# Mixing factors and the doubled half-size chunk moved from VectorE to GpSimd in a two-layer mixture-of-experts kernel

## The chip, the cores and the metric

The kernel runs on one core of a Trainium2 chip. The metric is the device time of one execution in microseconds; the times below are of separate executions. A core has five engines with queues of their own: TensorE (PE in the profile), VectorE (DVE), ScalarE (ACT), GpSimd (POOL) and SyncE (SP), which here only issues transfers. They meet through semaphores: an instruction raises one when it is done, and another engine's queue stops at a wait until it is raised.

## The reference

x is 4 batches of 512 rows with 512 columns. Two layers are added to it, each scaled by the hyperbolic tangent of a gate:

```python
x = x + tanh(g_xattn) * L0_xattn(layernorm(x), ids, ctx)       # each row by the one of 4 experts that its token id names
x = x + tanh(g_ffn)   * L0_ffn(layernorm(x), gate_W, W1, b1, W2, b2)

def L0_ffn(x, gate_W, W1, b1, W2, b2):
    gate_probs = softmax(x.mean(axis=1) @ gate_W.T)             # one choice for each batch, 6 experts
    topk_vals, topk_idx = top_k(gate_probs, 2)
    topk_vals = topk_vals / topk_vals.sum(-1, keepdims=True)
    h = gelu(x @ W1[topk_idx] + b1[topk_idx])                   # 352 hidden columns for each expert
    eo = h @ W2[topk_idx] + b2[topk_idx]
    return sum over the two experts of topk_vals * eo
```

Everything is float32.

## The kernel before

**Precision.** Every float32 operand is split into a high and a low part (`_hi`, `_lo`), each of a shorter type that TensorE multiplies fast. A product of two operands is three matmuls: high by low, high by high, low by high (L1311 to L1313, in `split_product`). ScalarE mostly makes the high part (`split_high`, L1194, for weights), VectorE the low part by subtraction (`split_low`, L928 to L937).

**First layer.** Until about 135 us the rows run in 19 tiles of 128, sorted by expert; GpSimd gathers them, takes the power that makes the inverse deviation (L544) and scatters the results to memory (L545), from where the second layer reads them again as 4 batches (`load_x1`). Beside the last tiles the first batch of the second layer is prepared.

**Second layer.** For each batch b: the two chosen experts have 704 hidden columns together, which are cut in six chunks of up to 128: three for s = 0, three for s = 1, and the last of s = 1 has half the size (64 rows, `LW`). TensorE makes the hidden chunks (`hidden`), ScalarE takes the GELU (`gelu_of`, L1201), VectorE multiplies by the mixing factor of the chunk's expert and splits the result (`weigh`, L978 and L979), and TensorE multiplies with the second weights (`output`). The order in `output` for s = 1 is chunk 0, then the half-size one (L1522, L1523), then chunk 1. TensorE waits for the weighing of a chunk by `a2_ready`.

**The half-size chunk.** Its hidden block is computed in both halves of the partitions. ScalarE copies one half out (L1211), VectorE adds it to the other (`fold`, L953), ScalarE takes the GELU into `act_last` (L1213). `weigh_last` then writes three things: the high part in the lower 64 partitions of `a2_hi` (L966), the weighted values whole in the lower 64 of `a2_lo` (L967), and the low part in the upper 64 of `a2_hi` (L968). The upper 64 partitions of `a2_lo` hold the mixing factors that bring in the second bias; `fill_bias` (L957) writes them. One product then does the work of several.

**The choice of experts.** GpSimd raises e to the logits less their largest (`exponents`, L589). On VectorE `scale_logits` makes these logits (L896 to L898), `choose` normalises and takes the two largest (L902 to L906) and raises `gate_ready`; `mixing` divides by their sum, multiplies by the gate and makes the bias factors (L910 to L920). SyncE waits for `gate_ready` in `load_experts`, reads the two expert numbers and issues the weights' transfers; ScalarE waits for it at the head of a batch and reads the numbers for its biases.

**Order.** Each engine's order is written out by hand, in `batch(b, more)` for the second layer. While batch b runs, the rows of b + 1 are normalised, turned and split, and those of b + 2 are taken apart in 16-bit words (`part_words`, L1173), turned by transfers and joined again (L622 on GpSimd, L1181 on ScalarE). GpSimd also rounds part of the second weights (`round_w2`, L613). VectorE's queue in batch 0 holds `weigh(0,1,0)`, `choose(1)`, `fold`, `fill_bias`, and later `mixing(1)`; in the next two batches `choose`, `mixing`, `weigh`, `fill_bias`, `fold`. `mixing(0)` and then the first weight split stand behind the last tile of the first layer.

## Time and profile before

| | us |
|---|---|
| median of 3 executions | 278.41 |
| lowest and highest | 277.38, 278.42 |
| the profiled execution's own time | 275.83 |
| its span in the profile | 273.9 |
| TensorE busy in the span | 264.5 (97%) |
| VectorE, ScalarE, GpSimd busy | 221.9, 145.5, 90.8 |

The profile is of one execution and lists each instruction with its start, its length and the idle time of its engine before it. The granted clock of TensorE was 0.999 of full speed over the span. A span on GpSimd is rough.

### The profile page before, as it was taken

The page shows a single profiled execution, that of the slowest core. Times are in us where ns is not written, and L with a number is a line of the kernel's source. Part 1 is how long each engine was busy: PE and PEld are TensorE (multiplying, and loading weights), DVE is VectorE, ACT ScalarE, POOL GpSimd, SP SyncE. Part 2 cuts the span into 40 slices and gives each one's busy share as a digit, 9 for nine tenths or more (in the row PEclk, how much of TensorE's full clock was granted, in tenths as well). Part 3 has the DMA queues.
Part 4 walks back from the last instruction along what each step waited for, and adds up shares of the span by engine and source line. Part 5 has one row for each costly group of instructions (what it writes and reads, how often), then busy time and mean ns, then how long its engine had stood idle before and what let it go on. Part 6 is the DMA issues. An engine that isn't in the chain of part 4 may idle for free.

```text
span 273.9 us, 4397 instructions
## 1 busy us (share of the span) xinstructions
PE 264.5 (97%) x1320; PEld 216.0 (79%) x1320; DVE 221.9 (81%) x512; ACT 145.5 (53%) x213; POOL 90.8 (33%) x124
## 2 busy tenths in 40 slices
PE   7999999999999999999899999979999999999995
PEld 6888888878888888888688877758778887788783
DVE  8898988888888799788797589799799787778074
ACT  4835322367777667755547133878177852544120
POOL 5565156556656566334243030031102210000000
PEclk9999999999999999999999999999999999999999
DMA  6870035275666986342961624997099603950004
GB/s 206 302 263 2 2 112 157 80 139 133 139 146 151 216 188 124 77 110 56 304 207 50 210 89 134 306 226 233 7 289 251 211 0 107 309 183 0 0 0 156
DMA packets 45282, 40.25 MB, mean 147 GB/s; under 512 B 25256, under 2 KB 33710, under 8 KB 45260
## 3 DMA queue, kind: packets, MB, share of 16 engines
q1 hardware_dynamic: 42048, 29.83, 41.5%
q0 software_dynamic: 3040, 9.98, 12.5%
q8 instruction: 12, 0.20, 0.3%
q10 hardware_dynamic: 172, 0.15, 0.2%
q14 instruction: 10, 0.08, 0.1%
HBM read 25.52 MB, written 9.19 MB: 127 GB/s over the span
## 4 chain that ended last, share of the span: by engine, by line
PE 69%; DVE 11%; issue 6%; DMA 4%; ACT 4%; POOL 2%; SPq 1%; ACTq 1%; POOLq 1%; DVEq 0%
PE bank L1337 38%; PE bank L1311 7%; PE bank L1313 7%; PE bank L1312 7%; PE bank L1328 3%; DMA raw_ctx<-in_ctx 2%; DMA w_raw<-in_L_ffn_W 2%; PE bank L1389 2%; POOL expo L589 1%; PE bank L1319 1%; PE bank L1522 1%; DVE ctx_lo L880 1%; PE bank L1523 1%; DVE x_even L987 1%; DVE ctx_hi L978 1%
## 5 line engine op out<-in xcount | busy, mean ns | idle before, releaser
L1311 PE MATMUL bank<-w_lo,ctx_hi 128*128 128x512 f32 x80 | 31.2, 391 | 0.3 <-DVE ctx_lo L979 0.3
L1313 PE MATMUL bank<-w_hi,ctx_lo 128*128 128x512 f32 x80 | 31.2, 390 | 0.0
L1312 PE MATMUL bank<-w_hi,ctx_hi 128*128 128x512 f32 x80 | 31.2, 390 | 0.0
L1201 ACT ACTIVATE act<-bank,tables 128x512 f32<-128x512 f32 x16 | 11.0, 688 | 33.2 <-PE bank L1313 32.3
L1311 PE MATMUL bank<-ctx_lo,w_hi 128*128 128x512 f32 x60 | 23.8, 397 | 1.4 <-ACT act L1201 1.1
L1194 ACT ACTIVATE w_hi<-w_raw 128x512 fp32r<-128x512 f32 (+3 forms) x22 | 21.0, 977 | 7.5 <-DMA w_raw<-in_L_ffn_W 7.5
L1337 PE MATMUL bank<-ctx_hi,hT_hi 128*128 (+1 forms) x80 | 23.4, 414 | 0.1
L1312 PE MATMUL bank<-ctx_hi,w_hi 128*128 128x512 f32 x60 | 23.4, 391 | 0.0
L1313 PE MATMUL bank<-ctx_hi,w_lo 128*128 128x512 f32 x60 | 23.4, 390 | 0.0
L1077 ACT ACTIVATE aT_hi<-bank 128x512 fp32r<-128x512 f32 x18 | 10.8, 598 | 23.6 <-PE bank L1328 23.6
L545 POOL DMA_INDIRECT x_scratch<-x_ring,put_rows x17 | 21.3, 1251 | 4.8 <-POOL x_ring L544 4.0
L533 POOL DMA_INDIRECT x_ring<-in_x,get_rows x17 | 17.0, 999 | 14.2 <-DVE put_rows L716 9.3
L1337 PE MATMUL bank<-ctx_lo,hT_hi 128*128 (+1 forms) x80 | 21.6, 392 | 0.0
L1337 PE MATMUL bank<-ctx_hi,hT_lo 128*128 (+1 forms) x80 | 21.6, 392 | 0.0
L1337 PE MATMUL bank<-ctx_hi,aT_hi 128*128 (+1 forms) x72 | 19.9, 398 | 0.0
L1337 PE MATMUL bank<-ctx_hi,aT_lo 128*128 (+1 forms) x72 | 19.6, 392 | 0.0
L544 POOL TENSOR_TENSOR x_ring<-x_ring,half 128x1 f32<-128x1 f32 x17 | 13.2, 779 | 19.0 <-DVE x_ring L740 18.9
L928 DVE TENSOR_TENSOR w_lo<-w_raw,w_hi 128x512 fp32r<-128x512 f32 (+2 forms) x16 | 17.1, 1087 | 3.0 <-ACT w_hi L1194 2.9
L1337 PE MATMUL bank<-ctx_lo,aT_hi 128*128 (+1 forms) x72 | 19.3, 390 | 0.0
L1311 PEld LDWEIGHTS bank<-w_lo,ctx_hi 128*128 128x128 f32 x80 | 15.0, 188 | 4.1 <-issue 0.7
L1128 ACT ACTIVATE row_words<-h 128x1024 uint16<-128x1024 uint16 x12 | 12.7, 1058 | 9.7 <-DVE h L750 9.7
L1337 PEld LDWEIGHTS bank<-ctx_lo,hT_hi 128*128 128x128 f32 x80 | 15.0, 188 | 3.5
(235 smaller groups left out, 636.1 us busy)
## 6 DMA issues: line engine op xcount, KB each, us to landing
raw_ctx<-in_ctx SPq DMA_DIRECT2D x4, 1024.0 KB, 7.6
w_raw<-in_L_ffn_W SPq DMA_DIRECT2D x8, 512.0 KB, 4.8
x_even<-x_scratch SPq DMA_DIRECT2D x8, 257.0 KB, 4.7
w_raw<-in_L_ffn_W SPq DMA_DIRECT2D x8, 256.0 KB, 4.1
w_raw<-in_L_ffn_W SPq DMA_DIRECT2D x4, 448.0 KB, 3.5
out<-x_even SPq DMA_DIRECT2D x7, 256.0 KB, 2.3
w_raw<-in_L_ffn_W SPq DMA_DIRECT2D x4, 384.0 KB, 6.3
x_odd<-x_scratch SPq DMA_DIRECT2D x4, 257.0 KB, 3.5
```

The costliest lines, as they stand in the source:

```text
L533: pool.indirect_dma_start(ring_place(r, 0, D), None, x_rows, bass.IndirectOffsetOnAxis(get_rows[:, j:j + 1], 0)).then_inc(gathered[r], 16)
L544: chain.run(pool.tensor_tensor(deviation, deviation, half[:, 0:1], ALU.pow), apart=True)
L545: pool.indirect_dma_start(x1_rows, bass.IndirectOffsetOnAxis(put_rows[:, j:j + 1], 0), ring_place(r, 0, DS), None).then_inc(scattered[r], 16)
L928: dve.tensor_tensor(part_of(lo, piece), part_of(raw, piece), part_of(hi, piece).bitcast(FP32), ALU.subtract).then_inc(lo_done[s], 1)
L1077: sc.activation(aT_hi[:, :, :].rearrange("p k t -> p (k t)"), aT_ps[:, :], ACT.Copy).then_inc(aT_hi_done, 1)
L1128: sc.activation(row_words[:, j % 2], h[:, :].bitcast(U16).rearrange("p (d g) -> p g d", g=2), ACT.Copy).then_inc(row_words_made, 1)
L1194: sc.activation(part_of(w_hi[s], piece, s), part_of(w_raw[s], piece, s), ACT.Copy).then_inc(hi_done[s], 1)
L1201: sc.activation(act[:, c % 2, :], hid_ps[k % 2][:, :], ACT.Gelu, bias=b1_of(s, c, slice(0, P), chosen[s])).then_inc(gelu_done, 1)
L1311: pe.matmul(dst, s_hi, m_lo, start=first, stop=False)
L1312: pe.matmul(dst, s_hi, m_hi, start=False, stop=False)
L1313: return pe.matmul(dst, s_lo, m_hi, start=False, stop=last)
L1337: return pe.matmul(dst[:, :], src[:, k, :], weights[:, bass.ds(e * (KD * F1) + k * F1, F1)], start=first, stop=last)
```

## The change

GpSimd takes over `mixing` for all batches: eleven operations, with a power of -1 in place of the reciprocal and three new masks (`sides`) in place of copies that stop at a partition. It also writes the whole of `a2_lo` for the half-size chunk in one operation over 128 partitions (`double_last`): GELU output times a factor that is zero in the upper half, plus a bias that is zero in the lower half. VectorE's `fill_bias` and the doubled rows in `weigh_last` go. TensorE waits for `last_doubled` besides `a2_ready`; VectorE waits for `mix_ready` ahead of a batch's first weighing.

Around it: the softmax is not normalised, since only the ratio of two exponentials counts, and the scaling of the logits is one operation shorter. `choose(1)` stands ahead of `weigh(0,1,0)`. The first weight split of batch 0 stands ahead of the last split of its rows. In batch 0 the next batch's third split stands behind `finish`. ScalarE reads the next batch's expert numbers right behind its last GELU, and takes the next batch's first GELU ahead of the last words pass. SyncE reads the second expert number behind its first transfer.

```diff
@@ load_experts (SyncE)
-                chosen = [sp.value_load(top_idx[0:1, s:s + 1], min_val=0, max_val=NE - 1) for s in range(2)]
-                one, two = chosen
+                one = sp.value_load(top_idx[0:1, 0:1], min_val=0, max_val=NE - 1)
...
                 sp.dma_start(part_of(first, 0), w1_cols(one, 0, P)).then_inc(w1_here[0], 16)
+                two = sp.value_load(top_idx[0:1, 1:2], min_val=0, max_val=NE - 1)
@@ GpSimd
+            pool.memset(inverse[:, :], -1.0).then_inc(inverse_made, 1)
...
+            pool.tensor_scalar(sides[:, 0:1], part[:, 0:1], float(MA), None, ALU.is_lt).then_inc(masks_made, 1)
+            pool.tensor_scalar(sides[:, 1:2], part[:, 0:1], float(MA), None, ALU.is_ge).then_inc(masks_made, 1)
+            pool.tensor_scalar(sides[:, 2:3], part[:, 0:1], float(LW), None, ALU.is_lt).then_inc(masks_made, 1)
...
+            def mixing(b):
+
+                at = (b % 2) * 4
+                wait_apart(pool, gate_ready, b + 1, waited)
+                run(pool.tensor_tensor(tsum[:, :], top[:, 0:1], top[:, 1:2], ALU.add))
+                run(pool.tensor_tensor(tinv[:, :], tsum[:, :], inverse[:, :], ALU.pow))
+                run(pool.tensor_scalar(mix[:, at:at + 2], top[:, 0:2], tinv[:, 0:1], tg[:, 1:2], ALU.mult, ALU.mult))
+                run(pool.tensor_copy(mix1[:, 0:2].bitcast(FP32R), mix[:, at:at + 2]))
+                run(pool.tensor_tensor(mix1[:, 2:4], mix[:, at:at + 2], mix1[:, 0:2], ALU.subtract))
+                run(pool.tensor_tensor(bias_mix[:, :], mix1[:, :], bias_mask[:, :], ALU.mult))
+                run(pool.tensor_tensor(bias_mix[:, 0:2], bias_mix[:, 0:2], bias_mix[:, 2:4], ALU.add))
+                run(pool.tensor_tensor(bias_of[:, b % 2:b % 2 + 1], bias_mix[:, 0:1], bias_mix[:, 1:2], ALU.add))
+                run(pool.tensor_tensor(mix1[:, 0:2], mix[:, at:at + 2], sides[:, 0:2], ALU.mult))
+                run(pool.tensor_tensor(mix[:, at + 3:at + 4], mix[:, at + 1:at + 2], sides[:, 2:3], ALU.mult))
+                pool.tensor_tensor(mix[:, at + 2:at + 3], mix1[:, 0:1], mix1[:, 1:2], ALU.add).then_inc(mix_ready, 1)
+
+            def double_last(b):
+
+                wait_pair(pool, b, 0)
+                pool.wait_ge(gelu_done, (2 * b + 1) * FC + ORDER[1].index(FC - 1) + 2)
+                pool.tensor_scalar(a2_lo[:, FC - 1, :], act_last[:, :], mix[:, (b % 2) * 4 + 3:(b % 2) * 4 + 4],
+                                   bias_of[:, b % 2:b % 2 + 1], ALU.mult, ALU.add).then_inc(last_doubled, 1)
...
+                if j == PREP + 4:
+                    pool.wait_ge(masks_made, 10)
+                    pool.wait_ge(tg_done, 1)
+                    mixing(0)
...
                 exponents(b + 1)
+                double_last(b)
+                mixing(b + 1)
+            double_last(B - 1)
@@ VectorE
             def scale_logits(b):
                 dve.wait_ge(logit_done, b + 1)
-                run(dve.tensor_scalar(logit[:, :], t_ps[0][:, 0:NE], 1.0 / S, None, ALU.mult))
-                run(dve.tensor_reduce(neg_max[:, :], logit[:, :], AX_X, ALU.max, negate=True))
-                dve.tensor_scalar(logit[:, :], logit[:, :], neg_max[:, 0:1], None, ALU.add).then_inc(neg_max_ready, 1)
+                run(dve.tensor_reduce(neg_max[:, :], t_ps[0][:, 0:NE], AX_X, ALU.max, negate=True))
+                dve.tensor_scalar(logit[:, :], t_ps[0][:, 0:NE], neg_max[:, 0:1], 1.0 / S, ALU.add, ALU.mult).then_inc(neg_max_ready, 1)
 
             def choose(b):
+                at_least(dve, mix_ready, b)
                 dve.wait_ge(expo_done, b + 1)
-                run(dve.tensor_reduce(esum[:, :], expo[:, :], AX_X, ALU.add))
-                run(dve.reciprocal(einv[:, :], esum[:, :]))
-                run(dve.tensor_scalar(prob[:, 0:NE], expo[:, :], einv[:, 0:1], None, ALU.mult), apart=True)
-                run(dve.max(top[:, :], prob[:, :]), apart=True)
-                dve.max_index(top_idx[:, :], top[:, :], prob[:, :]).then_inc(gate_ready, 1)
+                run(dve.max(top[:, :], expo[:, :]), apart=True)
+                dve.max_index(top_idx[:, :], top[:, :], expo[:, :]).then_inc(gate_ready, 1)
-
-            def mixing(b):
...
-            def fill_bias(b):
...
                 run(dve.tensor_scalar(a2_hi[0:LW, c, :], src, w, None, ALU.mult))
-                dve.tensor_scalar(a2_lo[0:LW, c, :], src, w, None, ALU.mult)
                 dve.scalar_tensor_tensor(a2_hi[LW:P, c, :], src, w, a2_hi[0:LW, c, :].bitcast(FP32),
                                          ALU.mult, ALU.subtract).then_inc(a2_ready, 1)
...
+                if j == TILES - 1:
+                    split_low(0, 0, 0)
                 if PREP + 3 <= j:
                     ffn_h_low(0, o_ps, [j - PREP - 3])
...
                 if j == TILES - 1:
-                    mixing(0)
-                    split_low(0, 0, 0)
                     split_low(0, 0, 1)
...
             def batch(b, more):
                 joined_ahead = by_dma(b + 1)
+                dve.wait_ge(mix_ready, b + 1)
                 weigh(b, 0, 0)
...
                 if b > 0:
                     if more:
                         choose(b + 1)
-                        mixing(b + 1)
                     weigh(b, 1, 0)
-                    fill_bias(b)
                     fold(b)
                 else:
+                    choose(b + 1)
                     weigh(b, 1, 0)
-                    choose(b + 1)
                     fold(b)
-                    fill_bias(b)
...
-                if b == 0:
-                    mixing(1)
-                if more:
-                    for piece in range(len(PARTS)):
-                        split_low(b + 1, 0, piece)
-                finish(b)
+                if more:
+                    split_low(b + 1, 0, 0)
+                    split_low(b + 1, 0, 1)
+                    if b > 0:
+                        split_low(b + 1, 0, 2)
+                finish(b)
+                if b == 0:
+                    split_low(b + 1, 0, 2)
@@ ScalarE
-                bring_tables(ACT.Gelu)
...
-                gelu_of(b, 0, 0, chosen)
                 split_high(b, 1, 0)
...
+                at_least(sc, last_doubled, b)
                 gelu_of(b, 0, 2, chosen)
...
                 if more:
+                    following = experts_of(b + 1)
                     split_high(b + 1, 0, 0)
                     split_high(b + 1, 0, 1)
                     if by_dma(b + 2):
                         part_words(b + 2, range(0, TT // 2))
                     split_high(b + 1, 0, 2)
                     if by_dma(b + 2):
-                        part_words(b + 2, range(TT // 2, TT))
+                        part_words(b + 2, [2])
+                    gelu_of(b + 1, 0, 0, following)
+                    if by_dma(b + 2):
+                        part_words(b + 2, [3])
+                    return following
@@ output (TensorE)
                     pe.wait_ge(a2_ready, (2 * b + s) * FC + ORDER[s].index(c) + 2)
+                    if s == 1 and c == FC - 1:
+                        pe.wait_ge(last_doubled, b + 1)
```

## Rows read from the trace of the kernel before

**Rows 1.** The page's first part: busy time, share of the span, instructions.

```profile
PE 264.5 (97%) x1320; PEld 216.0 (79%) x1320; DVE 221.9 (81%) x512; ACT 145.5 (53%) x213; POOL 90.8 (33%) x124
```

**Rows 2.** Timeline, end of the first layer: start, length, engine, line, operation, idle before.

```profile
134.19 0.15 DVE L910 TENSOR_TENSOR tsum<-top 128x1 f32<-128x1 f32 x1
...
136.80 0.47 PE L1311 MATMUL bank<-h2T_lo,w_hi 128*128 128x512 f32 x1 [1.31 <-issue]
...
140.33 0.57 POOL L544 TENSOR_TENSOR x_ring<-x_ring,half 128x1 f32<-128x1 f32 x1 [6.42 <-DVE x_ring L740]
```

**Rows 3.** Timeline, second half of batch 0.

```profile
161.79 1.22 DVE L937 TENSOR_TENSOR w_lo<-w_raw,w_hi 128x1024 fp32r<-128x1024 f32 x1
...
161.97 2.26 POOL L589 TENSOR_TENSOR expo<-euler,logit 128x6 f32<-128x6 f32 x1 [15.80 <-DVE logit L898]
...
162.93 0.48 DVE L978 TENSOR_SCALAR ctx_hi<-act,mix 128x512 fp32r<-128x512 f32 x1
...
165.21 0.16 DVE L906 FIND_INDEX8 top_idx<-top,prob 128x8 uint32<-128x8 f32 x1
...
165.74 0.39 PE L1311 MATMUL bank<-w_lo,ctx_hi 128*128 128x512 f32 x1
...
166.08 0.72 ACT L1213 ACTIVATE act_last<-act,tables 64x512 f32<-64x512 f32 x1 [1.18 <-DVE act L953]
...
167.95 0.74 DVE L968 SCALAR_TENSOR_TENSOR ctx_hi<-act_last,mix,ctx_hi 64x512 fp32r<-64x512 f32 x1
...
168.84 0.47 PE L1522 MATMUL bank<-w_hi,ctx_hi 128*128 128x512 f32 x1 [0.22 <-DVE ctx_hi L968]
```

**Rows 4.** Timeline, start of batch 1, TensorE and ScalarE.

```profile
173.90 0.47 PE L1311 MATMUL bank<-ctx_lo,w_hi 128*128 128x512 f32 x1 [0.23 <-issue]
...
176.31 1.99 ACT L1173 ACTIVATE words<-h 128x1024 uint16<-128x1024 uint16 x2
...
179.98 0.69 ACT L1201 ACTIVATE act<-bank,tables 128x512 f32<-128x512 f32 x1 [1.59 <-PE bank L1313]
...
180.72 0.51 PE L1311 MATMUL bank<-ctx_lo,w_hi 128*128 128x512 f32 x1 [1.13 <-ACT act L1201]
...
184.06 0.47 PE L1311 MATMUL bank<-w_lo,ctx_hi 128*128 128x512 f32 x1 [0.29 <-DVE ctx_lo L979]
```

**Rows 5.** Timeline of the same stretch, GpSimd's cast and what runs beside it.

```profile
180.01 1.47 POOL L613 CAST w_hi<-w_raw 128x1536 fp32r<-128x1536 f32 x1 [15.78 <-DMA w_raw<-in_L_ffn_W]
...
180.56 1.36 ACT L1194 ACTIVATE w_hi<-w_raw 128x512 fp32r<-128x512 f32 x2
180.70 1.06 DVE L978 TENSOR_SCALAR ctx_hi<-act,mix 128x512 fp32r<-128x512 f32 x1
```

**Rows 6.** GpSimd's groups by line: busy us, mean ns of one, idle before.

```profile
L530 POOL TENSOR_SCALAR w_raw<-col_h,w_raw 128x128 f16<-128x128 f16 x3 | 2.0, 669 | 2.4 <-DVE w_raw L694 2.4
...
L571 POOL TENSOR_SCALAR w_raw<-w_raw,ntile,shift 128x16 f32<-128x16 f32 x4 | 1.7, 422 | 0.4
```

**Rows 7.** Timeline, second halves of batch 1 and of batch 2.

```profile
195.79 0.69 ACT L1201 ACTIVATE act<-bank,tables 128x512 f32<-128x512 f32 x1 [4.82 <-PE bank L1313]
...
198.21 0.75 DVE L979 SCALAR_TENSOR_TENSOR ctx_lo<-act,mix,ctx_hi 128x512 fp32r<-128x512 f32 x1
...
200.52 0.72 ACT L1213 ACTIVATE act_last<-act,tables 64x512 f32<-64x512 f32 x1 [0.85 <-DVE act L953]
...
203.18 0.47 PE L1522 MATMUL bank<-w_hi,ctx_hi 128*128 128x512 f32 x1 [0.27 <-DVE ctx_hi L968]
...
227.89 0.69 ACT L1201 ACTIVATE act<-bank,tables 128x512 f32<-128x512 f32 x1 [4.98 <-PE bank L1313]
...
229.48 0.49 DVE L978 TENSOR_SCALAR ctx_hi<-act,mix 128x512 fp32r<-128x512 f32 x1
...
234.98 0.47 PE L1522 MATMUL bank<-w_hi,ctx_hi 128*128 128x512 f32 x1 [0.26 <-DVE ctx_hi L968]
```

**Rows 8.** Timeline, batch 2, TensorE's weight load for the logits of batch 3.

```profile
224.16 0.30 PEld L1478 LDWEIGHTS bank<-gate_sums,ones 128*128 128x128 f32 x2 [0.29 <-issue]
```

More of the change, by code:

```diff
@@ L315, in flamingo_kernel @@
         neg_max = sb("neg_max", [P, 1])
-        expo = sb("expo", [P, NE])
-        esum = sb("esum", [P, 1])
-        einv = sb("einv", [P, 1])
+        expo = sb("expo", [P, 8])
         euler = sb("euler", [P, NE])
-        prob = sb("prob", [P, 8])
         top = sb("top", [P, 8])
@@ L324, in flamingo_kernel @@
         tinv = sb("tinv", [P, 1])
+        inverse = sb("inverse", [P, 1])
+        sides = sb("sides", [P, 3])
         mix1 = sb("mix1", [P, 4])
-        mix = sb("mix", [P, 2 * 3])
+        mix = sb("mix", [P, 2 * 4])
         ids_here, gates_here, gw_here = sem("ids_here"), sem("gates_here"), sem("gw_here")
@@ L354, in flamingo_kernel @@
         expo_done, gate_ready = sem("expo_done"), sem("gate_ready")
+        mix_ready, last_doubled, inverse_made = sem("mix_ready"), sem("last_doubled"), sem("inverse_made")
         gate_sums_made = sem("gate_sums_made")
@@ L588, in exponents @@
                 pool.wait_ge(neg_max_ready, b + 1)
-                pool.tensor_tensor(expo[:, :], euler[:, :], logit[:, :], ALU.pow).then_inc(expo_done, 1)
+                pool.tensor_tensor(expo[:, 0:NE], euler[:, :], logit[:, :], ALU.pow).then_inc(expo_done, 1)
+            def mixing(b):
[17 more added lines that the diff above has]
+                                   bias_of[:, b % 2:b % 2 + 1], ALU.mult, ALU.add).then_inc(last_doubled, 1)
             pool.wait_ge(euler_made, 1)
+            pool.wait_ge(inverse_made, 1)
             for j in range(1, TILES):
@@ L666, in _ @@
             run(dve.tensor_tensor_scan(scan0[:, 1:1 + E * IDC], ones[:, 0:E * IDC], flat, 0.0, ALU.mult, ALU.add))
-            dve.memset(prob[:, :], -1.0).then_inc(pads_made, 1)
+            dve.memset(expo[:, NE:8], -1.0).then_inc(pads_made, 1)
             dve.wait_ge(counts_done, 1)
@@ L975, in weigh @@
                 src = act[:, c % 2, :] if c < FC - 1 else act_last[:, :]
-                column = (b % 2) * 3 + (s if c < FC - 1 else 2)
+                column = (b % 2) * 4 + (s if c < FC - 1 else 2)
                 w = mix[:, column:column + 1]
@@ L1231, in _, with experts_of, batch @@
             sc.wait_ge(gwT_copied, 1)
-            def batch(b, more):
-                bring_tables(ACT.Gelu)
+            def experts_of(b):
                 wait_apart(sc, gate_ready, b + 1, waited)
-                chosen = [sc.value_load(top_idx[0:1, s:s + 1], min_val=0, max_val=NE - 1) for s in range(2)]
+                return [sc.value_load(top_idx[0:1, s:s + 1], min_val=0, max_val=NE - 1) for s in range(2)]
+            def batch(b, more, chosen):
                 joined_ahead = by_dma(b + 1)
-                gelu_of(b, 0, 0, chosen)
                 split_high(b, 1, 0)
@@ L1261, in batch @@
                     if by_dma(b + 2):
-                        part_words(b + 2, range(TT // 2, TT))
+                        part_words(b + 2, [2])
[3 more added lines that the diff above has]
+                    return following
+            bring_tables(ACT.Gelu)
+            chosen = experts_of(0)
+            gelu_of(0, 0, 0, chosen)
             for b in range(0, B - 1):
-                batch(b, True)
-            batch(B - 1, False)
+                chosen = batch(b, True, chosen)
+            batch(B - 1, False, chosen)
             store_rows(sc, B - 1, TT - 1, halves_of(B - 1, TT - 1)[1], TT * B + 1)
```

18 lines of the change are left out of this document (2 added, 16 removed).

## The prediction

> **What bounds the kernel now.** I read the page's busy line first: TensorE works 97% of the span [rows 1], so a change on the other engines can pay only where TensorE stands idle. I then went through the timeline of TensorE alone for its idle entries from 135 us on, where the expert stage starts, and last through the timeline of all engines around each, to see which engine it waits for. In the flow a matmul is listed with 0.39 us, but the next one starts 0.226 us after it: in [rows 3] the one at 165.74 and the one that ends 0.22 before 168.84 (so it began at 168.23) are eleven steps apart. So an idle entry of 0.22 means that TensorE started 0.22 + 0.16 = 0.38 us later than it could have. The late starts, each taken so, except the first, which stands as listed:
> - 136.80, 1.31 us: VectorE's first split of the weights (L928) stands in its queue behind the mixing factors of batch 0, which begin with L910 at 134.19 [rows 2].
> - 168.84, 0.38 us: the weighted half-size chunk of batch 0 came late (L968, done at 168.69) [rows 3].
> - 173.90, 0.39 us; 180.72, 1.29 us; 184.06, 0.45 us: the start of batch 1. The first of them stands behind the mixing of batch 1; the second waits for a GELU (L1201) that ScalarE began only at 179.98, after 1.59 idle us in which it loaded expert numbers; the third waits for the next weighing [rows 4].
> - 203.18, 0.43 us, and 234.98, 0.42 us: the half-size chunk of batches 1 and 2 [rows 7].
>
> Together 4.67 us: no more than this is to be had.
>
> **Part 1: mixing(0) leaves VectorE, the first split moves ahead.** The split now has no mixing before it. Even if it only took the mixing's place at 134.19, with the 0.75 of L979, another VectorE operation of 128x512 with two inputs [rows 7], it would end at 134.94, before TensorE is free at 136.80 - 1.31 = 135.49. The wait goes: **-1.31**. Everything behind it in batch 0 hangs on TensorE and moves along; I go on in the times of before. The mixing on GpSimd is ten plain operations and a power. Bounds: 0.42 each, from the four small scalar operations with two column operands [rows 6], plus 0.57 for a power [rows 2], 4.8 us in all, and at least the power's 0.57. It delays the scatter of tile 16; the next scatter (140.33) had 6.42 us idle before it [rows 2], which hide it. If that cover were gone, batch 1's rows would come late by the excess. The three masks and the fill at the start stand in front of L530, which waited 2.4 us [rows 6]; nothing comes of them.
>
> **Part 2: choose(1) ahead of weigh(0,1,0).** This is where the change loses. GpSimd's power (L589) ends at 164.23, late because VectorE's split L937 (161.79 to 163.01) runs beside it: it took 2.26 us, where the power of one column takes 0.57 [rows 2, 3]. Scaling is one short operation less, but the power still can't get through before the split is over, so I leave its end at 164.2. Before, weighing (L978 and L979, 0.48 + 0.75 + 0.03 = 1.26 us [rows 3, 7]) filled that wait, from 162.93 to 164.19. Now VectorE stands until 164.2, then picks the two largest. Choosing took 165.37 - 164.23 = 1.14 for six operations [rows 3]; without the sum, the reciprocal and the product, which I put at half, 0.54. Weighing runs from 164.74 to 166.0. TensorE wants it at 165.74, a small wait that the next step swallows. From the end of this weighing to the end of the half-size GELU (copy, fold, GELU) it is 198.96 to 201.24 in batch 1, 2.28 us [rows 7], and in batch 0 nothing but this chain remains: T = 166.0 + 2.28 = 168.25.
>
> **Part 3: the doubled rows on GpSimd.** VectorE does L966 and L968 as before, without L967 and without the bias fill L957; GpSimd does one operation over 128x512 of length X; TensorE waits for both. X stands in no row. Lower bound: the cast of 1536 columns takes 1.47 [rows 5], a third is 0.49. Upper: L530, a scalar operation over 128 columns, 0.669; four times that is 2.68, but VectorE ran thirteen of the same kind beside it. I take 0.42 for the small operation with two column operands [rows 6] plus 496 columns at the cast's 0.96 ns, X = 0.9 us, since dtype and operands are nearest to these two.
> Do the two engines run side by side? While GpSimd's cast ran (180.01 to 181.48), VectorE's L978, undisturbed 0.48 [rows 3], took 1.06 and ended 0.28 after the cast [rows 5]. So I put them one after the other: 0.09 to wake (an estimate, below the last term), X, 0.28 left of L966, 0.75 for L968, and 0.15 to TensorE, as from L968's end to 168.84: T + X + 1.27.
> The Trainium skill's page "SBUF — State Buffer", section "Who interferes with whom", says that GpSimd and a VectorE operation with two SBUF inputs, or in a two-port mode, shut each other out for a whole instruction; the cast's row agrees, while L978 at 162.93 ran undisturbed inside GpSimd's power, which doesn't. By the rule the sum stands; without any blocking it would be the second rival's.
> The skill's "GPSIMD Engine Reference", section "Elementwise — side-by-side cycle accounting", has 769 ns for 512 elements of a one-input loop; as an estimate with X = 0.77 the sum would be about 0.1 us better.
>
> Batch 0: 168.25 + 0.9 + 1.27 = 170.4 against 168.84: **+1.56**. Batch 1: choosing ends some 0.9 earlier, so weighing starts when its GELU is done, 195.79 + 0.69 = 196.5, and ends at 197.8 instead of 198.96, so T = 200.07 and the chunk is there at 202.24; TensorE is free at 203.18 - 0.43 = 202.75. **-0.43**, slack 0.5. Batch 2: weighing starts at 228.6 instead of 229.48, 0.85 earlier, the GELU so at 234.98 - 1.94 - 0.85 = 232.19 (1.94 as in batch 1, 203.18 - 201.24), the chunk at 234.4; free at 234.56. **-0.42**, slack 0.2 [rows 7].
>
> **Part 4: the start of the next batch.** Without mixing(1) the first split is ready when TensorE comes: -0.39. The GELU of the next batch now stands ahead of the last words pass, and the expert numbers are read before the splits: -1.29. The second weighing then comes within a tenth of need: -0.45. These three are the TensorE-bound side of a race: with batch 0 later by 1.56, VectorE and ScalarE have that much more time, so I count them whole: **-2.13**. The cost: one words pass (1.99 / 2) and two splits (1.36) stand between the first two GELUs, with the GELU's 0.69 3.04 us, where TensorE needs 12 x 0.226 = 2.72 for its block [rows 4, 5]. The second GELU is 0.3 late, and in batch 2 VectorE has no reserve from there to the logits of batch 3, whose weight load sat idle 0.29 already [rows 8]: **+0.3**. Earlier weights (one number load less before the first transfer) meet ScalarE busy; nothing.
>
> Sum: -1.31 + 1.56 - 0.43 - 0.42 - 2.13 + 0.3 = **-2.4 us**. The profiled execution took 275.83 (span 273.9), so 273.4; the median shown is 278.41, 2.58 above it, so I predict **276.0**.
>
> **The rivals.** (a) *Given back.* X is 1.2 to 2.3, or mixing(1) and mixing(2), which now fall into weighings and splits, hold VectorE back by as much. At X = 1.5 batch 0 pays 2.16, batch 1 keeps 0.35 and batch 2 nothing: -1.31 + 2.16 - 0.35 - 2.13 + 0.3 = -1.3, 277.1. For it speaks L530, against it the cast.
> (b) *More.* The operation takes 0.49 and the engines don't block each other: batch 0's chunk then follows T by what it was before, 168.84 - 166.80 (L1213's end [rows 3]), less L967, which I put at L978's 0.48: 1.56, so at 169.8, +0.96, and the 0.3 disappears: -3.3, 275.1. L978's undisturbed run inside the power speaks for it, L978 behind the cast against.
> (c) *Slower: GpSimd becomes the bound.* If the operation costs by columns as L530 does, X = 2.68, TensorE waits for last_doubled in every batch: batch 0 +3.34, batch 1 200.07 + 2.68 + 1.27 = 204.02, +0.84, batch 2 +1.16, in all -1.31 + 3.34 + 0.84 + 1.16 - 2.13 + 0.3 = +2.2, 280.6. The sum of these terms is 3X - 5.8, so it turns at X = 1.9 and passes 0.5% (1.4 us, about what a measurement of this kernel can tell from no change) at 2.4.
>
> **How the numbers follow.** Forecast 0.50 (its own range 275.2 to 277.0), (a) 0.25, (b) 0.16, (c) 0.09. Faster by over 0.5%, below 277.0, are the forecast and (b): 0.66. Within it (a): 0.25. Slower (c): 0.09. The range reaches down to 274.5, beyond (b) toward the 4.67 us of all late starts (273.7), and up to 278.0, through most of (a): some 0.05 lies below and 0.15 above.
>
> **What would show it.** In the changed trace: no idle TensorE before the first weight product (part 1); a wait of TensorE in batch 0 of over 1 us before L1522's successor, with VectorE idle ahead of its choosing (part 2); the doubled operation's length, and L966's successor stretched beside it (part 3); an unbroken TensorE from batch 1's first product to its first output product, and a small gap before the logits of batch 3 (part 4). Wrong would make it a GpSimd operation above 1.9 us, or mixing on GpSimd that is still running when batch 1's first weighing is due.

## The result and the profile after

The changed kernel took 273.65 us (median of 4 runs, 272.99 to 274.02) against 278.42 before on the same chip: 0.9861 of the time before, 95% interval 0.9821 to 0.9901. Measured again beside the experiments it was 0.9854 (0.9809 to 0.9899) and 0.9886 (0.9845 to 0.9927). On the 278.41 us of the prediction that is 274.5, 274.3 and 275.2, a gain of 3.2 to 4.1 us. The forecast was 276.0, a gain of 2.4; the sign held, the size was about 1.6 us short. 274.5 lies below the forecast's own 275.2 to 277.0 and at the lower end of the whole range.

The busy line of the changed kernel's page and its chain of waits:

```profile
PE 265.9 (98%) x1320; PEld 219.0 (81%) x1320; DVE 211.4 (78%) x452; ACT 145.0 (53%) x210; POOL 117.7 (43%) x176
...
PE 91%; DVE 4%; ACT 2%; POOL 1%; issue 0%; DVEq 0%; ACTq 0%
```

Against [rows 1] VectorE lost 10.5 us and 60 instructions, GpSimd gained 27 us, and TensorE is busy for 98%.

The profiled execution took 273.8 us (span 271.9), only 2.0 less than that of before (275.83, 273.9). The first 20 us hide the rest. Timeline of TensorE, before and then after, the transpositions at the start:

```profile
4.78 1.31 PE L1275 MATMUL bank<-ident 128*128 128x128 f32 x10
...
16.70 0.66 PE L1319 MATMUL bank<-ident,h 128*128 128x128 f32 x4 [0.34 <-DVE h L750]
```

```profile
5.04 2.40 PE L1295 MATMUL bank<-ident 128*128 128x128 f32 x10
...
18.67 0.66 PE L1339 MATMUL bank<-ident,h 128*128 128x128 f32 x4 [0.34 <-DVE h L785]
```

The same ten transpositions took 2.40 instead of 1.31, and the first rows were turned 1.97 later. The change puts only four small GpSimd operations at the start. The same kernel was profiled twice more: in e9 the row starts at 18.27, with 2.40 again, in e11 at 16.90, with 1.31. So it differs between executions of one program. Four of the eleven profiles with those operations have the 2.40 and none of the three without (one of these has 1.88), so whether the change makes it more frequent stays open. The end varies too: the last 128 KB of the output landed 2.0 to 4.3 us after their issue. So below I count from the first turned row (16.70 and 18.67), and the late starts of TensorE behind it. The table has the start of marked matmuls, each less that of the first turned row:

| marked start | before | after | gain so far | forecast so far |
|---|---|---|---|---|
| first product with the expert weights | 120.10 | 118.61 | 1.49 | 1.31 |
| rows of batch 1 turned | 139.30 | 137.74 | 1.56 | 1.31 |
| half-size chunk, batch 0 | 152.14 | 151.57 | 0.57 | -0.25 |
| half-size hidden block of batch 1 | 178.73 | 175.69 | 3.04 | 1.88 |
| half-size chunk, batch 1 | 186.48 | 183.00 | 3.48 | 2.31 |
| half-size chunk, batch 2 | 218.28 | 214.33 | 3.95 | 2.43 |
| last matmul | 253.56 | 249.55 | 4.01 | 2.43 |

-4.01, +1.97 of the start and +0.04 behind the last matmul make the 2.0 of the spans.

All that answers to [rows 3], second half of batch 0, timeline of the changed kernel:

```profile
162.00 1.21 DVE L955 TENSOR_TENSOR w_lo<-w_raw,w_hi 128x1024 fp32r<-128x1024 f32 x1
...
162.18 2.27 POOL L593 TENSOR_TENSOR expo<-euler,logit 128x6 f32<-128x6 f32 x1 [15.60 <-DVE logit L932]
...
164.54 0.17 DVE L937 MAX8 top<-expo 128x8 f32<-128x8 f32 x1 [1.33 <-POOL expo L593]
...
164.83 0.16 DVE L938 FIND_INDEX8 top_idx<-top,expo 128x8 uint32<-128x8 f32 x1
...
165.41 0.75 DVE L990 SCALAR_TENSOR_TENSOR ctx_lo<-act,mix,ctx_hi 128x512 fp32r<-128x512 f32 x1
...
167.72 0.72 ACT L1224 ACTIVATE act_last<-act,tables 64x512 f32<-64x512 f32 x1 [0.85 <-DVE act L971]
...
168.48 0.48 DVE L978 TENSOR_SCALAR ctx_hi<-act_last,mix 64x512 fp32r<-64x512 f32 x1 [0.44 <-ACT act_last L1224]
168.63 0.97 POOL L615 TENSOR_SCALAR ctx_lo<-act_last,mix,bias_of 128x512 fp32r<-128x512 f32 x1 [4.18 <-ACT act_last L1224]
...
168.99 1.14 DVE L979 SCALAR_TENSOR_TENSOR ctx_hi<-act_last,mix,ctx_hi 64x512 fp32r<-64x512 f32 x1
...
170.24 0.47 PE L1544 MATMUL bank<-w_hi,ctx_hi 128*128 128x512 f32 x1 [0.93 <-DVE ctx_hi L979]
170.54 0.40 PE L1545 MATMUL bank<-w_lo,ctx_lo 128*128 128x512 f32 x1
170.78 0.39 PE L1544 MATMUL bank<-w_hi,ctx_hi 128*128 128x512 f32 x1
```

VectorE stands 1.33 us for the power, weighs from 164.90 to 166.16, and the chunk is 1.09 us late for TensorE, the one idle entry that is left from 125 us on (the weighed chunk ahead of it came 0.15 late, at 166.30). It also shows something that my list of late starts left out: after a stop the second matmul follows 0.30 behind the first instead of 0.23, so each stop costs 0.08 more than its wait.

In batch 1, the same place [rows 7]:

```profile
199.04 0.48 DVE L978 TENSOR_SCALAR ctx_hi<-act_last,mix 64x512 fp32r<-64x512 f32 x1
199.19 0.98 POOL L615 TENSOR_SCALAR ctx_lo<-act_last,mix,bias_of 128x512 fp32r<-128x512 f32 x1 [5.60 <-ACT act_last L1224]
...
199.55 1.15 DVE L979 SCALAR_TENSOR_TENSOR ctx_hi<-act_last,mix,ctx_hi 64x512 fp32r<-64x512 f32 x1
...
201.67 0.39 PE L1544 MATMUL bank<-w_hi,ctx_hi 128*128 128x512 f32 x1
```

The chunk is ready at 200.70, 0.97 ahead of its use, and TensorE doesn't stop.

### The profile page after: what moved, and what is told of

The parts are those of the page before. It is cut to its first block, busy times and chain, and to the rows that moved or that the text cites. A ratio compares the mean times of both kernels' runs of the same rounds, so it can differ in the third digit from the quotient of the medians.

```text
span 271.9 us, 4389 instructions
## 1 busy us (share of the span) xinstructions
PE 265.9 (98%) x1320; PEld 219.0 (81%) x1320; DVE 211.4 (78%) x452; ACT 145.0 (53%) x210; POOL 117.7 (43%) x176
## 4 chain that ended last, share of the span: by engine, by line
PE 91%; DVE 4%; ACT 2%; POOL 1%; issue 0%; DVEq 0%; ACTq 0%
PE bank L1357 39%; PE bank L1331 12%; PE bank L1333 12%; PE bank L1332 12%; PE bank L1348 3%; PE bank L1409 2%; PE bank L1544 1%; PE bank L1545 1%; PE bank L1299 1%; PE bank L1339 1%; PE bank L1512 1%; DVE x_even L998 1%; PE bank L1295 1%; POOL expo L593 1%; PE bank L1511 1%; DVE ctx_lo L809 1%
## 5 line engine op out<-in xcount | busy, mean ns | idle before, releaser
L615 POOL TENSOR_SCALAR ctx_lo<-act_last,mix,bias_of 128x512 fp32r<-128x512 f32 x4 | 3.9, 978 | 38.0 <-ACT act_last L1224 38.0
L989 DVE TENSOR_SCALAR ctx_hi<-act,mix 128x512 fp32r<-128x512 f32 x16 | 8.9, 559 | 14.6 <-ACT act L1212 13.0
L593 POOL TENSOR_TENSOR expo<-euler,logit 128x6 f32<-128x6 f32 x4 | 6.4, 1589 | 31.5 <-DVE logit L932 31.5
L542 POOL TENSOR_TENSOR rstd<-ve,half 128x1 f32<-128x1 f32 x19 | 10.8, 571 | 20.0 <-DVE ve L764 20.0
```

What stands on the lines that cost most here:

```text
L542: pool.tensor_tensor(rstd1[:, :], ve1[:, :], half[:, 0:1], ALU.pow).then_inc(rstd_ready, 1)
L593: pool.tensor_tensor(expo[:, 0:NE], euler[:, :], logit[:, :], ALU.pow).then_inc(expo_done, 1)
```

## The experiments

Twelve runs: nine new kernels, the changed kernel twice more (e9, e11) and e2 once more (e10). Since starts and ends vary, the table gives beside the ratios what the traces show: TensorE's late starts at the places named (0.1 us and more), and the time from the turning of batch 1's rows (156.00 in the trace of before) to the start of the last matmul.

| kernel | ratio to before | late: chunk of batch 0 | late: start of batch 1 | late: chunks of batches 1, 2 | rows turned to last matmul |
|---|---|---|---|---|---|
| before | 1 | 0.38 | 0.39, 1.29, 0.45 | 0.43, 0.42 | 114.26 |
| changed | 0.9861 | 1.09 | none | none | 111.81 |
| e9, e11: changed again | 0.9854, 0.9886 | 1.08, 1.12 | none | none | 111.86, 111.79 |
| e1 choice behind the weighing | 0.9798 (0.9772 to 0.9823) | none | 0.41 | none | 110.85 |
| e2, e10 split behind too | 0.9816 (0.9783 to 0.9849), 0.9814 (0.9785 to 0.9843) | none | none | none | 110.33, 110.31 |
| e3 first split ahead, before else | 0.9987 (0.9958 to 1.0017) | 0.37 | 0.40, 1.32, 0.45 | 0.45, 0.39 | 114.33 |
| e8 e3 with ScalarE's new order | 0.9980 (0.9949 to 1.0011) | 0.38 | 0.39, 1.55 | 0.44, 0.70 | 114.35 |
| e4 ScalarE's old order | 0.9831 (0.9774 to 0.9889) | 1.09 | 0.43 | none | 112.34 |
| e5 doubled operation twice | 0.9827 (0.9771 to 0.9884) | 1.79 | none | none, 0.11 | 112.89 |
| e6 doubled rows on VectorE | 0.9818 (0.9772 to 0.9864) | 1.33 | none | none | 112.11 |
| e7 mixing on VectorE | 0.9949 (0.9919 to 0.9980) | 1.12 | 0.79, 0.13 | 0.33, 0.26 | 113.76 |
| e12 VectorE waits for GpSimd | one time, 272.93 | 1.76 | none | none | 112.63 |

**Batch 0: e1 and e2.** e1:

```
                 else:
-                    choose(b + 1)
                     weigh(b, 1, 0)
+                    choose(b + 1)
                     fold(b)
```

> The changed kernel with choose(1) behind weigh(0,1,0) again, as before the change. Theory (the choice ahead of the weighing is a loss: VectorE idles 1.33 us for GpSimd's power there): weighing ends 1.7 us earlier, the half-size GELU ends some 1.2 us earlier because the fold still stands behind the choice, TensorE's late start of 1.09 us ahead of the half-size product in batch 0 falls below 0.2 and the one of 0.15 us ahead of the second half's first product goes; the kernel gains 0.9 to 1.2 us over the changed one, all later gaps stay shut. Rival (the order was chosen for the weights of batch 1: the later choice delays the transfers): the gap in batch 0 shuts but one of 0.5 us or more opens at the first products of batch 1, and the time stays.

The chunk's late start is gone. The price stands at the next batch, where a weighing is 0.41 late, and the sum is 0.96 us better than the changed kernel. The expectation that all later gaps stay shut failed there. (The rows of batch 1 came 0.84 late in this execution, because VectorE waited 2.19 for a transfer of rows; the column on the right starts behind that.)

e2 takes the split away from beside the power as well:

```
-                if not joined_ahead:
+                if not joined_ahead and b > 0:
                     split_low(b, 1, 2)
...
                 else:
-                    choose(b + 1)
                     weigh(b, 1, 0)
+                    choose(b + 1)
+                    split_low(b, 1, 2)
                     fold(b)
```

> As the kernel with the choice behind the weighing, and in batch 0 the last weight split of the second half (two inputs, 1024 columns, 1.21 us) stands behind the choice instead of ahead of it. Theory (GpSimd's power of 6 columns takes 2.27 us there and 1.34 in the other batches because that split shuts it out): the power takes 1.3 to 1.5 us, the choice ends about 0.9 us earlier, and TensorE starts late nowhere in batch 0 behind the first weight product; 1.0 to 1.3 us gained over the changed kernel. Rival (the power's 2.27 us have another reason, as its place or a cold routine): it stays above 2 us.

> The changed kernel with one split of batch 0 (128x1024) and the weighing put ahead of the choice, as e2_split_behind, in more rounds and beside the changed kernel. Theory, that GpSimd's powers are held up by VectorE's two-input split: powers 1.36 us again, no late start behind the first weight product, 1.0 to 1.5 us less than the changed kernel. Rival, that the one profile of it was a lucky one: times within 0.3 us of the changed kernel's.

> The changed kernel once more, for its start: in its first profiled execution TensorE's first transposes of the context took 2.77 us instead of 1.53, and the first transposed row tile came at 18.7 us instead of 16.7. Theory (the start varies from execution to execution and has nothing to do with the change): here the first transposed tile comes at 16.7 to 17.3 us, and from it to the last matmul it is 249.3 to 249.8 us again, against 253.6 before. Rival (GpSimd's four more operations at the start delay it): it comes at 18 us or later again.

> The changed kernel once more, as the measure for the other two: 0.985 of the kernel before, one late start of 1.1 us at batch 0's first weighted chunk.

Of the two repeats of the changed kernel, e9 missed its expectation of the start (18.27, as given above); from the first turned row to the last matmul it took 249.69, as expected.

Timeline of e2, second half of batch 0:

```profile
160.59 1.36 POOL L593 TENSOR_TENSOR expo<-euler,logit 128x6 f32<-128x6 f32 x1 [15.60 <-DVE logit L932]
160.61 0.49 DVE L989 TENSOR_SCALAR ctx_hi<-act,mix 128x512 fp32r<-128x512 f32 x1
161.13 0.75 DVE L990 SCALAR_TENSOR_TENSOR ctx_lo<-act,mix,ctx_hi 128x512 fp32r<-128x512 f32 x1
...
162.42 1.21 DVE L955 TENSOR_TENSOR w_lo<-w_raw,w_hi 128x1024 fp32r<-128x1024 f32 x1
...
165.26 0.97 POOL L615 TENSOR_SCALAR ctx_lo<-act_last,mix,bias_of 128x512 fp32r<-128x512 f32 x1 [3.31 <-ACT act_last L1225]
...
165.63 1.14 DVE L979 SCALAR_TENSOR_TENSOR ctx_hi<-act_last,mix,ctx_hi 64x512 fp32r<-64x512 f32 x1
...
167.27 0.39 PE L1545 MATMUL bank<-w_hi,ctx_hi 128*128 128x512 f32 x1
```

The power takes 1.36 instead of 2.27: the split had held it up for 0.91. That it is the split which delays it, the prediction had read from [rows 3]. The weighing runs inside the power with its 0.49 and 0.75 unchanged. The chunk is ready at 166.77, and TensorE comes for it at 167.27; no late start is left behind the first weight product. Two profiles agree (110.33, 110.31), so the rival of a lucky execution falls. Against the changed kernel on the same chip, 272.3 to 274.04, the two intervals (0.9785 to 0.9843, and 0.9845 to 0.9927) just don't meet: e2 is faster than both kernels. e1 and e2 can't be told apart by their times. From the first turned row to the last matmul e2 takes 248.08 against 253.56 before, 5.48 less. So the prediction's "no more than this is to be had" (4.67) was too low: its list left out the slow step behind each of the seven stops, some 0.6 together.

**The start of batch 1: e3, e8, e4, e7.** e3 is the kernel before with mixing(0) a tile earlier, still on VectorE, and the first split ahead:

```
                 if j == TILES - 1:
+                    split_low(0, 0, 0)
                 if PREP + 3 <= j:
...
-                if j == TILES - 1:
+                if j == PREP + 5:
                     mixing(0)
-                    split_low(0, 0, 0)
+                if j == TILES - 1:
                     split_low(0, 0, 1)
```

> The kernel before, with mixing(0) one tile earlier on VectorE and the first weight split ahead of the last split of batch 0's rows; GpSimd does nothing new. Theory (the first 1.3 to 1.6 us come from the order on VectorE and not from GpSimd): TensorE's late start of 1.3 us ahead of the first weight product goes, the other six late starts of the kernel before stay within 0.1 us each, and the kernel is 1.3 to 1.6 us faster than before. Rival (VectorE has no room for the mixing there): a new gap of TensorE of 0.5 us or more within the last tiles, and under 0.7 us gained.

The first weight product comes 1.53 earlier, as with GpSimd's mixing (1.49). So this part of the gain needs the order and not GpSimd. In this execution 0.6 of it were lost again 1.28 behind, at a product of the first layer's last tile that waited for ScalarE (L1230), and the end was 0.87 earlier in the trace; the time can't be told from no change, so the 1.3 to 1.6 expected are not shown by it. The other six late starts stay.

e8 is e3 with ScalarE's order of the changed kernel:

```
+                    following = experts_of(b + 1)
                     split_high(b + 1, 0, 0)
...
-                        part_words(b + 2, range(TT // 2, TT))
+                        part_words(b + 2, [2])
+                    gelu_of(b + 1, 0, 0, following)
+                    if by_dma(b + 2):
+                        part_words(b + 2, [3])
```

> As the one with the first split ahead and mixing on VectorE, and ScalarE in the changed kernel's order: expert numbers read behind the last GELU, the next batch's first GELU ahead of the last words pass. Theory (order makes most of the gain): the late starts of 1.29 and 0.44 us at the start of batch 1 shrink to under 0.5 together; those of the half-size chunk (0.38, 0.44, 0.42) and the 0.39 of the first product of batch 1 stay, since mixing, bias rows and doubled rows are still VectorE's; 2.5 to 3.2 us faster than before, against 4.0 for the whole change. Rival (without the relief of VectorE the earlier GELU is of no use): the weighing of the next batch waits in VectorE's queue, and the start of batch 1 keeps 1 us or more of late starts.

The GELU now starts at 176.16 without a wait, and the 1.29 late start behind it is gone, but the weighing is late in its place. VectorE stood 1.66 for ScalarE's third split, which this kernel still has ahead of `finish`, and takes up the weighing only at 179.41:

```profile
175.34 1.76 DVE L928 TENSOR_TENSOR w_lo<-w_raw,w_hi 128x1536 fp32r<-128x1536 f32 x1 [1.66 <-ACT w_hi L1196]
...
179.41 0.85 DVE L978 TENSOR_SCALAR ctx_hi<-act,mix 128x512 fp32r<-128x512 f32 x1
...
180.30 0.75 DVE L979 SCALAR_TENSOR_TENSOR ctx_lo<-act,mix,ctx_hi 128x512 fp32r<-128x512 f32 x1
180.97 0.48 DVE L978 TENSOR_SCALAR ctx_hi<-act,mix 128x512 fp32r<-128x512 f32 x1
181.49 0.75 DVE L979 SCALAR_TENSOR_TENSOR ctx_lo<-act,mix,ctx_hi 128x512 fp32r<-128x512 f32 x1
...
182.49 0.47 PE L1321 MATMUL bank<-w_lo,ctx_hi 128*128 128x512 f32 x1 [1.39 <-DVE ctx_lo L979]
```

114.35 against 114.33: the new order alone brings nothing.

e4 is the reverse, the changed kernel with ScalarE's order of before (the diff of e8 turned round):

> The changed kernel with ScalarE's order of before: expert numbers read at the head of a batch, the batch's first GELU behind all words passes. Theory (the 1.29 us at the start of batch 1 are ScalarE's order alone, and GpSimd's relief of VectorE alone doesn't shut them): a late start of 1.2 us or more ahead of the third block of batch 1 is back; the other late starts stay as in the changed kernel; 1.0 to 1.4 us lost against it. Rival (with VectorE relieved ScalarE gets through earlier too): under 0.6 us lost.

```profile
178.37 0.69 ACT L1212 ACTIVATE act<-bank,tables 128x512 f32<-128x512 f32 x1 [1.66 <-issue]
...
182.45 0.47 PE L1323 MATMUL bank<-w_lo,ctx_hi 128*128 128x512 f32 x1 [0.27 <-DVE ctx_lo L990]
```

The GELU again stands 1.66 us behind the loading of the numbers, and TensorE doesn't wait for it. One late start of 0.43 is back, and the end is 0.5 us later. So the 1.29 of [rows 4] isn't the order's alone; of the start of batch 1 the order is worth 0.5 where VectorE is relieved. What else made the GELU earlier is in the traces: the index search of batch 1's choice (FIND_INDEX8) begins 9.21 us behind the turned rows in the kernels before and e8, and 8.42 in the changed one, e4 and e7; ScalarE's split of the 1024 columns that are fetched for it begins 6.4 to 6.7 behind that in all five. So the weights come 0.8 earlier with the choice; no run moves the choice alone.

e7 has the factors made by VectorE again, a tile earlier for batch 0 and behind the weighing for batch 1, and the doubled operation on GpSimd:

```
+                if j == PREP + 5:
+                    mixing(0)
...
                         choose(b + 1)
+                        mixing(b + 1)
...
+                if b == 0:
+                    mixing(1)
```

> The changed kernel with the factors of mixing made by VectorE again (with its reciprocal), a tile earlier for batch 0 and ahead of the first split of batch 1 for batch 1; the one doubled operation stays on GpSimd, and ScalarE keeps its new order. Theory, that GpSimd's making of the factors is what frees VectorE at the start of batch 1: its 1.8 us (171.28 to 173.11 in the profile of before) come back into VectorE's queue there, some of them onto TensorE: a late start of 0.4 to 1.5 us between 172 and 184 us, and the end 0.5 to 1.5 us behind that of the changed kernel, counted from batch 0's first weighted chunk on. Rival, that the doubled rows are what frees it (0.49, 0.48 and 0.49 us off VectorE's queue between 165.98 and 167.95): no late start behind batch 0's chunk over 0.1 us, and the time of the changed kernel within 0.3 us.

```profile
172.41 0.15 DVE L926 TENSOR_TENSOR tsum<-top 128x1 f32<-128x1 f32 x1
...
174.50 0.16 DVE L936 TENSOR_TENSOR mix<-mix 128x1 f32<-128x1 f32 x1
174.57 1.82 DVE L944 TENSOR_TENSOR w_lo<-w_raw,w_hi 128x512 fp32r<-128x512 f32 x2
...
175.36 0.47 PE L1334 MATMUL bank<-ctx_lo,w_hi 128*128 128x512 f32 x1 [0.63 <-issue]
```

The eleven small operations hold the split for 2.2 us, TensorE starts 0.79 late, and 0.33 and 0.26 are back at the chunks of batches 1 and 2. The end is 1.95 behind the changed kernel's, more than the 0.5 to 1.5 expected. The theory holds in kind: most of the gain behind the turned rows (114.26 to 111.81, 2.45) hangs on the factors being off VectorE.

**The doubled operation: e5, e6, e12.** e5 does it twice:

```
+                run(pool.tensor_scalar(a2_lo[:, FC - 1, :], act_last[:, :], mix[:, (b % 2) * 4 + 3:(b % 2) * 4 + 4],
+                                       bias_of[:, b % 2:b % 2 + 1], ALU.mult, ALU.add))
                 pool.tensor_scalar(a2_lo[:, FC - 1, :], act_last[:, :], mix[:, (b % 2) * 4 + 3:(b % 2) * 4 + 4],
```

> The changed kernel with GpSimd's doubled operation issued twice, so that TensorE's signal comes some 1.05 us later. Theory (only batch 0 has no slack; in batches 1 to 3 the chunk is ready 0.8 us or more before TensorE wants it): the late start of 1.09 us in batch 0 grows by 0.5 to 1.1, no other exceeds 0.4, and the kernel loses 0.6 to 1.3 us against the changed one. Rival (GpSimd's operation is what TensorE waits for in every batch): a late start of over 0.6 us in each of batches 0 to 2, 2.5 us or more lost.

```profile
166.95 0.98 POOL L615 TENSOR_SCALAR ctx_lo<-act_last,mix,bias_of 128x512 fp32r<-128x512 f32 x1 [4.19 <-ACT act_last L1226]
167.31 1.15 DVE L981 SCALAR_TENSOR_TENSOR ctx_hi<-act_last,mix,ctx_hi 64x512 fp32r<-64x512 f32 x1
...
168.03 1.08 POOL L617 TENSOR_SCALAR ctx_lo<-act_last,mix,bias_of 128x512 fp32r<-128x512 f32 x1
...
169.25 0.47 PE L1546 MATMUL bank<-w_hi,ctx_hi 128*128 128x512 f32 x1 [1.63 <-POOL ctx_lo L617]
```

1.08 us more on GpSimd make batch 0's chunk 0.7 later (late start 1.79 against 1.08); batches 1 and 2 have room for it, but for 0.11. The last matmul comes 1.08 later in the trace (112.89); the time is not measurably different.

e6 gives the doubled rows and the bias rows back to VectorE, and leaves the factors on GpSimd:

```
-                double_last(b)
                 mixing(b + 1)
-            double_last(B - 1)
...
                 run(dve.tensor_scalar(a2_hi[0:LW, c, :], src, w, None, ALU.mult))
+                dve.tensor_scalar(a2_lo[0:LW, c, :], src, w, None, ALU.mult)
...
                     weigh(b, 1, 0)
                     fold(b)
+                    fill_bias(b)
```

> The changed kernel with the doubled rows and the bias rows back on VectorE (two operations of 64x512, as before), mixing still on GpSimd. Theory (the gain behind the first weight product comes from mixing leaving VectorE and from the order, the doubled operation buys little): the late start of 1.09 us in batch 0 becomes 1.1 to 1.7, the ones of the half-size chunk in batches 1 and 2 stay shut; 0.1 to 0.6 us lost. Rival (taking the doubled rows off VectorE is what pays): late starts of 0.3 us or more in batches 1 and 2 as well, 1 us or more lost.

```profile
168.32 0.47 DVE L982 TENSOR_SCALAR ctx_hi<-act_last,mix 64x512 fp32r<-64x512 f32 x1
...
168.83 0.48 DVE L983 TENSOR_SCALAR ctx_lo<-act_last,mix 64x512 fp32r<-64x512 f32 x1
...
169.32 0.74 DVE L984 SCALAR_TENSOR_TENSOR ctx_hi<-act_last,mix,ctx_hi 64x512 fp32r<-64x512 f32 x1
...
170.22 0.47 PE L1548 MATMUL bank<-w_hi,ctx_hi 128*128 128x512 f32 x1 [1.17 <-DVE ctx_hi L984]
```

From the end of the half-size GELU (168.18) to TensorE it is 2.04 with three operations on VectorE, as before, and 1.80 with GpSimd's. So the doubled operation gives 0.25 us, once.

e12 makes VectorE wait for GpSimd, so that each runs alone:

```
             def weigh_last(b):
                 dve.wait_ge(gelu_done, (2 * b + 1) * FC + ORDER[1].index(FC - 1) + 2)
+                dve.wait_ge(last_doubled, b + 1)
```

> The changed kernel with one wait more: VectorE begins its two operations on the half-size chunk (64x512 scale, 64x512 with two inputs) only when GpSimd's doubled operation is done, so that each runs alone. Theory, that the two engines take turns: in the changed kernel VectorE's scale had begun 0.15 us ahead of GpSimd's operation and held it up until it ended, and GpSimd's operation then held up VectorE's second one. In the changed kernel GpSimd ends 0.64 us behind the end of VectorE's scale, in e5_doubled_twice its second operation ends 0.65 behind the end of VectorE's operation; alone it would then take 0.64 to 0.7 us instead of 0.97, and VectorE's two 0.48 and 0.74. From the end of the half-size GELU to TensorE some 0.19 + 0.65 + 0.1 + 0.48 + 0.03 + 0.74 + 0.11 = 2.3 us, a late start of 1.6 us in batch 0. Rival, that the operation takes 0.97 whatever runs beside it: 0.97 again, 2.6 us to TensorE and a late start of 1.9 us.

```profile
166.94 0.77 POOL L615 TENSOR_SCALAR ctx_lo<-act_last,mix,bias_of 128x512 fp32r<-128x512 f32 x1 [4.19 <-ACT act_last L1225]
...
167.82 0.48 DVE L979 TENSOR_SCALAR ctx_hi<-act_last,mix 64x512 fp32r<-64x512 f32 x1 [1.47 <-POOL ctx_lo L615]
...
168.33 0.75 DVE L980 SCALAR_TENSOR_TENSOR ctx_hi<-act_last,mix,ctx_hi 64x512 fp32r<-64x512 f32 x1
...
169.18 0.47 PE L1545 MATMUL bank<-w_hi,ctx_hi 128*128 128x512 f32 x1 [1.60 <-DVE ctx_hi L980]
```

Alone the operation takes 0.77, not 0.97 to 0.98, in all four batches: the rival of a fixed 0.97 falls, and the theory's 0.64 to 0.7 is a tenth low. To TensorE it is 2.42 us (2.3 and 2.6 were expected), against 1.80 when the two run beside each other. So beside VectorE GpSimd's operation takes 0.2 more, and VectorE's second one 0.4 more; the overlap saves 0.6 all the same. That they take turns fits these rows and those under Part 3 below.

## Why the prediction was right in its sign and short in its size

**Part 1** held, though e3 shows that GpSimd isn't needed for it. VectorE's first split starts at 135.55 in the changed kernel and TensorE doesn't stop. 1.49 against 1.31, one restart of 0.08 among it, and 1.56 at the turned rows. GpSimd's factors for batch 0 took from 130.28 to 133.74, 3.5 us, below my bound of 4.8, and ahead of the scatter's need.

**Part 2** held nearly. The times of the changed trace are 0.48 above those that I argued in (1.97 of the start less 1.49). The power was expected to end at 164.2 + 0.48 = 164.68 and ended at 164.45; choosing took 0.45 to the start of the weighing against 0.54; from the end of weighing to T were 2.28, as forecast. T came 0.3 earlier than forecast (the terms of T add up to 168.28, not 168.25).

**Part 3**, the term of batch 0, was sized wrong: +1.56 forecast, 0.99 measured (the gain so far falls from 1.56 to 0.57). Some 0.3 of that is the earlier T. The rest is the step that failed, "So I put them one after the other", T + X + 1.27. The length X was 0.98 against 0.9, close enough, and with it the step gives 2.25. It was 1.80. The rows fit turns, but in another order than I had assumed, with GpSimd's operation first. VectorE's scale began 0.15 ahead of it and kept its plain 0.48; GpSimd's operation ended 0.64 behind the scale, and VectorE's second operation, 1.14 instead of 0.74, ended 0.53 behind that. From the half-size GELU's end it is 0.04 + 0.48 + 0.64 + 0.53 + 0.11 = 1.80. (The 0.09 to wake was 0.19.)

In the cast that I had taken for the rule [rows 5], the order is the other one: it began 0.69 ahead of L978. The changed kernel shows the same two instructions in both orders, here in its first profile and in e9:

```profile
178.67 1.47 POOL L645 CAST w_hi<-w_raw 128x1536 fp32r<-128x1536 f32 x1 [2.17 <-DMA w_raw<-in_L_ffn_W]
178.75 1.67 DVE L989 TENSOR_SCALAR ctx_hi<-act,mix 128x512 fp32r<-128x512 f32 x1
```

```profile
178.46 0.49 DVE L989 TENSOR_SCALAR ctx_hi<-act,mix 128x512 fp32r<-128x512 f32 x1
178.77 1.50 POOL L645 CAST w_hi<-w_raw 128x1536 fp32r<-128x1536 f32 x1 [3.10 <-DMA w_raw<-in_L_ffn_W]
```

Behind the cast by 0.08, the scale takes 1.67 and ends 0.28 after it, as in [rows 5]; ahead of it by 0.31, it keeps 0.49. In e5 a scale that began 0.46 behind the doubled operation itself took 0.90. So in these rows it is the earlier start that decides. No run sets the order by itself, and beside a power it doesn't hold: the scale of [rows 3] began 0.96 behind the power and kept its 0.48.

The Trainium skill's page "SBUF — State Buffer", section "Who interferes with whom", has VectorE's operations with two SBUF inputs and GpSimd shut each other out: the 0.4 on the second operation and the 0.91 on the power are in line with that, the unchanged 0.75 of the weighing inside e2's power isn't. The Trainium skill's "GPSIMD Engine Reference", section "Elementwise — side-by-side cycle accounting", with its 769 ns, agrees with the 0.77 of e12, though not with the 0.98 beside VectorE. The terms of batches 1 and 2, -0.43 and -0.42, came as 0.44 and 0.47 in the table, with more room than forecast (0.97 us in batch 1).

**Part 4** had nearly the right sum and the wrong credit. 2.13 was forecast and 2.47 came (0.57 to 3.04), part of it the three restarts that I hadn't counted (0.24). But I gave the 1.29 to ScalarE's order, and e4 and e8 show that this alone is worth nothing and, with the rest, 0.5. The larger part needs a VectorE free of the factors (e7). Two more things changed with it that no run takes alone: the choice comes 0.8 earlier, and VectorE no longer stands 1.5 us for ScalarE's third split (1.66 in e8), since that split now stands behind `finish`. And "earlier weights meet ScalarE busy; nothing" isn't borne out: ScalarE's split of the weights followed the choice by 6.4 to 6.7 us in the five traces. The +0.3 at the logits of batch 3 didn't come: there is no idle entry. The second GELU of batch 1 did start 2.78 behind the first (177.97, 180.75), not 3.04.

So the 1.6 us between -2.4 and -4.0 are 0.57 of batch 0's chunk, 0.3 of the logits, 0.25 of Part 1 and 0.34 of the start of batch 1; 0.1 is spread over the rest. Of the rivals, (b) had the nearer time (275.1), but by luck: X isn't 0.49, and its "no blocking" falls with e12. The engines hold each other up, at less cost than the forecast had it. Rivals (a) and (c) needed X above 1.2; e5 shows what a longer one would have done: 0.7 us for 1.08 more, nearly all in batch 0. The mixing of batch 1 on GpSimd did stretch, as (a) feared (169.58 to 176.50, 6.9 us against 3.5 for batch 0), but the first weighing that needs it starts at 178.75.

What stays open: why the first transpositions run at half their pace in some executions; the profile's column for the granted clock reads 1.00 over 4.8 to 10 us in both executions shown above.

## What to carry to other kernels

Before you move work off an engine, list the idle time of the bounding engine by stage, and ask for each stretch which queue ends last there once the first wait is gone: here ScalarE's order without VectorE's relief brought nothing, the relief without the order left 0.5, and the two together took all of it. Before two engines are put one after the other in a sum, look at which of the two operations starts first: in these rows the earlier one kept its length. Where an operation is put ahead of another in a queue because its result is urgent, look at what it waits for: the choice waited for a power which waited for a split, and to put both behind the weighing (e2) gave back 1.5 us more. Compare such edits by marked instructions in the trace, not by spans, when the start of the program varies by as much as the gain.

## What the runs showed that I had not expected

- A GpSimd power over 128x6 took 1.36 us beside VectorE's weighing and 2.27 beside a split with two 128x1024 inputs that began 0.18 ahead of it; the weighing, whose second operation also has two inputs, cost it nothing.
- Small operations of GpSimd (128x1 to 128x4, about 0.2 us) were stretched up to 2.12 beside VectorE's splits:

```profile
131.64 0.18 POOL L602 CAST mix<-mix 128x2 fp32r<-128x2 f32 x1
...
172.47 2.12 POOL L602 CAST mix<-mix 128x2 fp32r<-128x2 f32 x1
```

  Both rows are of the changed kernel, batch 0 and batch 1; the second ends at 174.59, when the two splits of 172.73 to 174.55 are over. It began beside a VectorE operation ahead of them that ends at 172.81.
- TensorE resumes after a stop with one step of 0.30 to 0.34 us instead of 0.23.
